# Token probabilities copied by ScalarE, and two steps of the next pair moved ahead on TensorE

## The chip, the cores and the metric

The kernel runs on one core of a Trainium2 chip. The metric is the device time of one execution in microseconds. TensorE is called PE here, VectorE DVE, ScalarE ACT, GpSimd POOL and SyncE SP, as in the profile; PEld is PE's load of stationary operands.

## What is computed

A cross attention block over 16 sequences of 128 tokens (width 320, 8 heads of 40). Three attentions follow one another: the tokens over 124 context rows, the channels of 4 further context rows over the tokens, and the result of the second over those 4 rows.

```python
enc, ca = ctx[:, :124], ctx[:, 124:]
hs     = mha(x @ Wq, enc @ Wk, enc @ Wv)                 # token attention
ca_q1  = einsum('btc,th->bch', ca, Wq_ca)[:, indices]    # 128 channels as queries
ca_hs1 = mha(ca_q1, x, x)                                # channel attention
ca_hs2 = mha(ca_hs1 @ Wq, ca @ Wk_ca, ca @ Wv_ca)        # over 4 tokens
out    = (hs + ca_hs2) @ Wout + b_out + x
```

## The kernel before

The 16 sequences go through in 8 pairs. Every engine has its own program, written out by hand, with a `body(at)` for a pair; the first and the last pair are variants (`at.kind` "first" and "last"), and the six between run as three turns of a loop of two pairs. Engines meet at semaphores only, and each engine takes its instructions strictly in the order written. Each pair has four units of scores: 0 and 1 are the channel attention of its two sequences, 2 and 3 the token attention. Unit 4 of a pair is unit 0 of the next, and it is begun inside the pair before.

PSUM is used as four sets of two banks: `scores`, `turned`, and the two rings `bank_a` (drained by ACT) and `bank_d` (drained by DVE).

The end of a pair, round which the change lies, goes so. PE weighs unit 2 (`weigh(at, 2)`, L1261: 8 heads, two matmuls each in the trace), turns the probabilities of unit 3 (`turn_probs`, L1232, 8 transposes into `turned`), computes the channel scores of unit 4 (`channel_scores`, L1194, lines L1198, 8 matmuls into `scores`; it needs `m_rows`, which DVE copies in `front` "MsT"), projects the values of the next pair ("V0" and "V1", L1076) and weighs unit 3. DVE copies the turned probabilities out (`turned_copy`, L850, two copies of 124x512), takes the maxima of unit 4 (`maxima`, L816), splits them into three bf16 parts (`split_max`, L823, four small instructions, the last at L838), and they are turned by PE (`turn_stack`, L1203) in the midst of the last weighing, after the seventh of its eight heads. DVE then puts the turned maxima into `ca_less` (`place`, L841, four copies), and the next pair begins on PE with `scores_turned` (L1210, L1214), which needs them. What follows on PE there, in order, is the rest of the channel attention and the projection of the pair before.

ACT does the exponentials of units 2 and 3 (`exps`, L620, L627, 8 with a sum each), then "QT01", and in the next body the rounded copies of x (`high_x`), of V0, of V1 and of the context, and then `exps_turned` (L612, L616: two exponentials of 128x512 out of `turned`). POOL subtracts the rounded copies of x and of the context (`low_inputs`, L459, instruction L465, three and two subtractions), widens `hs` of the second sequence (`twice(1)`, L497, L499), and builds `m_stack`. PE's `turn_hidden(at, 1)` of the next pair waits for `twice(1)`.

In the first pair DVE also splits a weight product; SP then issues 16 transfers of `vw_stack` (L404), and PE waits for them in the second pair (L1309).

After the loop, PE sums the projection of the last two sequences: `turn_last` (turns of `hs` into `scores`), `add_hidden` (L1312, eight matmuls, L1322) and `add_probs3` (L1304, one matmul, L1309), the latter from `turn_probs3` and ACT's `copy_probs3`. ACT and DVE split the turned `hs` into a high and a low part (`last_hidden`, L924), and DVE adds the residual (L937).

Of the kernel before, what the change touches and what calls it, by code (L numbers as in the profile page):

```python
# [10 lines left out]
ALU = mybir.AluOpType  # L11
# [4 lines left out]
HEADS = 8  # L16
# [123 lines left out]
def attention(nc, x, x_cols, x_heads, ctx_cols, ca_cols, ca_picked, Wq, WqT, Wk, Wv, Wq_ca, Wk_ca,  # L140
              Wv_ca, Wout, Wout_heads, masks_in, out):
    with ExitStack() as stack:
# [279 lines left out]
        def _(pool):  # L422
# [36 lines left out]
            def low_inputs(at):  # L459

                for src, parts, per, done in ((xT, xT_r, X_SPLIT, x_split),
                                              (ctxT, ctxT_r, CTX_SPLIT, ctx_split)):
                    pool.wait_ge(done, at.lin(per, per + 1))
                    for c in range(per - 1):
                        gp.tensor_tensor(parts[1][:, c, :], src[:, c, :], parts[0][:, c, :],  # L465
                                         ALU.subtract).then_inc(done, 1)
# [35 lines left out]
            def body(at):  # L502

                if at.kind != "last":
                    low_inputs(at)
                if at.kind != "first":
                    pool.wait_ge(d_drained, RING_D.ago(at, "PV3")[0] + 1)
                    twice(1)
                if at.kind != "last":
                    stack_m(at)  # L510
                pool.wait_ge(d_drained, RING_D.no(at, "PV2")[0] + 1)
                twice(0)
                if at.kind == "last":
                    pool.wait_ge(d_drained, RING_D.no(at, "PV3")[0] + 1)
                    twice(1)
# [5 lines left out]
        def _(act):  # L521
# [139 lines left out]

            def body(at):
# [19 lines left out]
                if more:  # L682
                    front(at, "QM")
                    front(at, "MT")
                    front(at, "XG")
                    exps3(at)
                exps(unit(at, 3), 1, KEYS)
                if not more:
                    exps3(at)
                if more:  # L690
                    front(at, "QT01")

# [5 lines left out]
            copy_probs3("epilogue")  # L698
# [3 lines left out]
        def _(dve):  # L702
# [147 lines left out]
            def turned_copy(n, keys):  # L850
                for half in range(2):
                    dve.wait_ge(turned_full, n * 2 + (half + 1))
                    copy(probsT[0:keys, 4 * half:4 * half + 4, :],
                         turned[half][0:keys, :].rearrange("k (h q) -> k h q", h=4)) \
                        .then_inc(turned_out, 1)

# [125 lines left out]
            def body(at):  # L982
# [24 lines left out]
                if more:  # L1007
                    norm(at, 1)
                    over_heads(at, 1)
                    softmax3_start(at)  # L1010
                turned_copy(unit(at, 2), KEYS)
                maxima(unit(at, 3), KEYS)
                if not more:
                    norm(at, 1)
                    over_heads(at, 1)
                    softmax3_start(at)
# [9 lines left out]
                turned_copy(unit(at, 3), KEYS)  # L1026
# [10 lines left out]
                if not more:  # L1037
                    softmax3_end(at)
# [8 lines left out]
        def _(pe):  # L1047
# [146 lines left out]
            def channel_scores(n, at, b):  # L1194

                for half in range(2):
                    for k in range(4):
# [63 lines left out]
            def weigh(at, k):  # L1261
# [3 lines left out]
                for h in range(HEADS):  # L1265
# [5 lines left out]
                    if k == 3 and h == HEADS - 2 and at.kind != "last":  # L1271
                        turn_stack(at.next(), 0)
# [90 lines left out]
            def body(at):  # L1363
# [42 lines left out]
                weigh(at, 2)  # L1406
                turn_probs(unit(at, 3), KEYS)
                if more:
                    got_d(at, "MsT")
                    channel_scores(unit(at, 4), at.next(), 0)  # L1410
# [4 lines left out]
                else:  # L1415

                    turn_last(0)
# [5 lines left out]
            add_hidden("epilogue", 0, dst, True, False)  # L1423
            turn_last(1)
            turn_probs3("epilogue")
            add_probs3("epilogue", 0, dst, start=False, stop=True).then_inc(d_filled, 1)
# [72 lines left out]
```

## Time and profile before

| | us |
|---|---|
| median of 3 runs | 267.26 |
| lowest, highest | 266.33, 269.22 |
| the profiled execution, its own time | 268.47 |
| its span, first to last instruction | 266.7 |
| busy PE / DVE / ACT / POOL | 229.2 / 197.3 / 117.0 / 54.6 |

The profile is of one execution. Its span is shorter than its time by 1.77 us, which lie around the first and the last instruction. In a timeline, instructions of one kind in a row stand as one line with their count; the idle time in square brackets is that of the engine just before, and behind it stands what ended it. The granted clock is TensorE's: 1.00 is 2.4 GHz and 0.50 is 1.2 GHz.

### The profile page before, as it was taken

The numbers are of one execution on the slowest core, as the hardware profiler recorded it, in microseconds if no ns is written. First come the engines' busy times: TensorE is split into PE (matmuls) and PEld (weight loads), VectorE is DVE, ScalarE is ACT, GpSimd is POOL, SyncE is SP. The second block draws the span as 40 slices with busy tenths as digits, with TensorE's granted clock in tenths as the row PEclk, the third lists the DMA queues.
The fourth block names the chain that finished last, engine by engine and source line by source line (L and its number), as shares of the span: only waits on it lengthen the run. The fifth ranks groups of instructions, "written<-read, shape, count | busy, mean of one in ns | idle before, by whom it ended". The sixth has DMA issues, their size and how long they took to land.

```text
span 266.7 us, 5765 instructions
## 1 busy us (share of the span) xinstructions
PE 229.2 (86%) x1802; PEld 200.1 (75%) x1802; DVE 197.3 (74%) x548; ACT 117.0 (44%) x422; POOL 54.6 (20%) x138
## 2 busy tenths in 40 slices
PE   0389599998299989998999979998999799987895
PEld 0289576988188968798779967995889588965794
DVE  2866957878365987598769885987789777976742
ACT  3236715162315634544462636264527552646401
POOL 3520260305000350035003410342033203000000
PEclk9999959999859998999799999997999999999957
DMA  7992230049804300350014101410061002001001
GB/s 232 262 281 83 55 95 5 2 99 215 137 25 143 89 2 0 104 152 1 0 56 153 43 0 54 150 48 0 30 167 55 0 25 74 0 2 49 1 2 49
DMA packets 12181, 19.61 MB, mean 74 GB/s; under 512 B 1462, under 2 KB 8470, under 8 KB 12166
## 3 DMA queue, kind: packets, MB, share of 16 engines
q1 hardware_dynamic: 11343, 18.30, 25.2%
q10 hardware_dynamic: 823, 1.11, 1.4%
q8 instruction: 8, 0.13, 0.2%
q14 instruction: 7, 0.06, 0.1%
HBM read 14.17 MB, written 2.62 MB: 63 GB/s over the span
## 4 chain that ended last, share of the span: by engine, by line
PE 35%; DVE 35%; ACT 11%; issue 9%; DMA 4%; SPq 4%; DVEq 1%; ACTq 0%
ACT probs L627 8%; DVE neg_max L819 7%; DVE k_blocks L799 4%; PE bank_d L1071 4%; SPq L404 4%; PE bank_d L1322 3%; DVE ca_less L706 3%; PE bank_a L1076 3%; PE scores L1226 3%; PE scores L1071 2%; PE bank_d L1122 2%; PE bank_d L1269 2%; PE turned L1214 2%; DVE scores L882 2%; PE bank_d L1076 2%
## 5 line engine op out<-in xcount | busy, mean ns | idle before, releaser
L627 ACT ACTIVATE probs<-scores,neg_max 128x124 f32<-128x124 f32 x128 | 44.6, 377 | 12.8 <-DVE neg_max L819 12.8
L819 DVE TENSOR_REDUCE neg_max<-scores 128x4 f32<-128x512 f32 (+1 forms) x64 | 40.7, 675 | 4.4 <-PE scores L1198 2.7
L1076 PE MATMUL bank_a<-xT_r,wq_r 128*120 128x256 f32 (+1 forms) x192 | 28.7, 302 | 11.2 <-DVE xT_r L734 11.2
L616 ACT ACTIVATE probsT<-turned 128x512 f32<-128x512 f32 x32 | 17.4, 594 | 46.4 <-PE turned L1214 46.4
L1076 PEld LDWEIGHTS bank_a<-xT_r,wq_r 128*120 128x120 f32 (+1 forms) x192 | 25.4, 193 | 12.7 <-issue 12.5
L1269 PE MATMUL bank_d<-v_sb,probsT 124*128 124x40 f32 x256 | 32.9, 286 | 0.0
L1269 PEld LDWEIGHTS bank_d<-v_sb,probsT 124*128 124x128 f32 x256 | 32.4, 201 | 0.0
L627 ACT ACTIVATION_READ_ACCUMULATOR probs<-scores,neg_max 128x1 f32 x128 | 28.1, 219 | 0.0
L1322 PE MATMUL bank_d<-wout_r,hsT_r 128*128 128x320 f32 x128 | 25.6, 344 | 0.0
L1226 PE MATMUL scores<-k_blocks,qT 120*128 120x372 f32 (+2 forms) x96 | 24.3, 390 | 0.0
L451 POOL TENSOR_TENSOR m_parts<-m,zeros 128x64 bf16<-128x64 f32 x7 | 2.3, 322 | 104.1 <-ACT m L523 104.1
L706 DVE COPY probsT<-turned 124x512 f32<-124x512 f32 x32 | 20.6, 683 | 2.7 <-PE turned L1071 2.6
L1322 PEld LDWEIGHTS bank_d<-wout_r,hsT_r 128*128 128x128 f32 x128 | 21.8, 212 | 0.1
L1226 PEld LDWEIGHTS scores<-k_blocks,qT 120*128 120x128 f32 x96 | 15.5, 200 | 7.0 <-DVE hsT_r L917 1.9
L499 POOL TENSOR_TENSOR hs<-hs,zeros 128x64 f32<-128x64 f32 x16 | 5.1, 320 | 69.3 <-DVE hs L874 69.3
L799 DVE TENSOR_SCALAR k_blocks<-bank_d,masks 120x248 f32<-120x248 f32 x48 | 19.1, 467 | 0.0
L706 DVE COPY ca_less<-scores 32x128 bf16<-32x128 bf16 x64 | 14.1, 220 | 6.2 <-PE scores L1071 5.5
L1076 PE MATMUL bank_d<-ctxT_r,wk_r 128*120 128x248 f32 (+1 forms) x120 | 18.1, 294 | 0.6 <-DVE g_blocks L976 0.5
L1071 PE MATMUL turned<-ident,probs 128*124 128x128 f32 x128 | 17.4, 279 | 0.7 <-ACT probs L627 0.7
L864 DVE RECIPROCAL recip<-bank_d 128x8 f32<-128x8 f32 x16 | 3.3, 207 | 19.6 <-PE bank_d L1071 19.3
L1214 PE MATMUL turned<-ca_less,m_rows 128*128 128x512 bf16 x32 | 11.9, 460 | 5.9 <-DVE ca_less L706 5.9
L1076 PEld LDWEIGHTS bank_d<-ctxT_r,wk_r 128*120 128x120 f32 (+1 forms) x120 | 15.9, 190 | 1.1 <-DVE g_blocks L976 0.8
(134 smaller groups left out, 427.0 us busy)
## 6 DMA issues: line engine op xcount, KB each, us to landing
xT<-in_x_cols SPq DMA_DIRECT2D x8, 384.0 KB, 4.3
x_h<-in_x_heads SPq DMA_DIRECT2D x8, 360.0 KB, 3.6
x_sb<-in_x SPq DMA_DIRECT2D x8, 320.0 KB, 3.2
vw_stack<-vw_part SPq DMA_DIRECT2D x16, 160.0 KB, 4.8
out<-out_sb SPq DMA_DIRECT2D x16, 160.0 KB, 1.8
ctxT<-in_ctx_cols SPq DMA_DIRECT2D x8, 256.0 KB, 4.3
wqT<-in_WqT ACTq DMA_DIRECT2D x1, 506.2 KB, 7.2
wq<-in_Wq ACTq DMA_DIRECT2D x1, 480.0 KB, 4.8
```

The costliest lines, as they stand in the source:

```text
L404: sp.dma_start(vw_stack[HT * slot:HT * slot + HT].bitcast(F32) .rearrange("p (n s) h -> p n s h", s=4)[:, :, r, :], vw_parts[part][HT * r: ...
L616: nc.scalar.activation(probsT[:, 4 * half:4 * half + 4, :], turned[half].rearrange("k (h q) -> k h q", h=4), ACT.Exp) \
L627: last = nc.scalar.activation(probs[:, h, 0:keys], scores[half][:, k * keys:(k + 1) * keys], ACT.Exp, bias=neg_max[:, h:h + 1], accum_out= ...
L706: return v.tensor_copy(dst, src)
L799: ins = v.tensor_scalar(k_blocks[:, c, j], src[0:KC, c * 2 * KEYS:(c + 1) * 2 * KEYS] .rearrange("p (b k) -> p b k", b=2), hmask[:, 0, j, ...
L819: v.tensor_reduce(neg_max[:, 4 * half:4 * half + 4], scores[half][:, 0:4 * keys].rearrange("q (h k) -> q h k", h=4), AX.X, ALU.max, negate ...
L1071: return nc.tensor.transpose(dst, src, (ident if eye is None else eye)[0:rows, 0:rows])
L1076: ins = mm(dst, stationary(w, half, c), moving(w, half, c), start=first and i == 0, stop=last and i == len(steps) - 1)
L1214: mm(turned[half][:, :], m_rows[:, b, half, :], ca_less[:, :, :].rearrange("p j q -> p (j q)"), start=True, stop=True) \
L1226: last = mm(scores[half][:, col:col + width], qT[0:rows, at.par, c, tok], keys[:, j:j + heads, b, :], start=True, stop=True)
L1269: last = mm(dst[:, h * D:(h + 1) * D], probsT[0:keys, h, :], v_sb[0:keys, at.par, b, h * D:(h + 1) * D], start=True, stop=True)
L1322: ins = mm(dst[:, 0:HID], hsT_r[half][:, b, c, :], wout_r[:, w, :], start=first and i == 0, stop=last and i == len(X_PASSES) - 1)
```

## The change

ACT copies the turned probabilities of units 2 and 3, in place of DVE. PE computes the channel scores of the next pair ahead of the turns of unit 3, each half behind the exponentials that read the same bank, and turns the stacked maxima after three heads of the last weighing in place of seven. POOL does the low part of x ahead of `twice(1)` and that of the context behind it. In the last pair DVE does the third softmax's first half ahead of the maxima of unit 3 and its second half right behind them; PE turns its result ahead of `turn_last(0)`, and the projection of the last but one sequence is closed before `turn_last(1)`.

```diff
@@ gpsimd
-            def low_inputs(at):
-                for src, parts, per, done in ((xT, xT_r, X_SPLIT, x_split),
-                                              (ctxT, ctxT_r, CTX_SPLIT, ctx_split)):
-                    ...
+            def low(at, src, parts, per, done):
+                pool.wait_ge(done, at.lin(per, per + 1))
+                for c in range(per - 1):
+                    gp.tensor_tensor(parts[1][:, c, :], src[:, c, :], parts[0][:, c, :],
+                                     ALU.subtract).then_inc(done, 1)
 body:
                 if at.kind != "last":
-                    low_inputs(at)
+                    low(at, xT, xT_r, X_SPLIT, x_split)
                 if at.kind != "first":
                     pool.wait_ge(d_drained, RING_D.ago(at, "PV3")[0] + 1)
                     twice(1)
                 if at.kind != "last":
+                    low(at, ctxT, ctxT_r, CTX_SPLIT, ctx_split)
                     stack_m(at)
@@ scalar
+            def copy_turned(n):
+                for half in range(2):
+                    act.wait_ge(turned_full, n * 2 + (half + 1))
+                    copy(probsT[0:KEYS, 4 * half:4 * half + 4, :],
+                         turned[half][0:KEYS, :].rearrange("k (h q) -> k h q", h=4)) \
+                        .then_inc(turned_out, 1)
 body:
                 copy_tiles(at, 1)
                 if more:
                     front(at, "QM")
+                copy_turned(unit(at, 2))
+                if more:
                     front(at, "MT")
                     front(at, "XG")
-                    exps3(at)
+                exps3(at)
                 exps(unit(at, 3), 1, KEYS)
+                if more:
+                    front(at, "QT01")
+                copy_turned(unit(at, 3))
                 if not more:
-                    exps3(at)
-                if more:
-                    front(at, "QT01")
+                    copy_probs3("epilogue")
             pairs(act, body)
...
-            copy_probs3("epilogue")
@@ vector
-            def turned_copy(n, keys):
-                ...
 body:
-                if more:
-                    norm(at, 1)
-                    over_heads(at, 1)
-                    softmax3_start(at)
-                turned_copy(unit(at, 2), KEYS)
+                norm(at, 1)
+                over_heads(at, 1)
+                softmax3_start(at)
                 maxima(unit(at, 3), KEYS)
                 if not more:
-                    norm(at, 1)
-                    over_heads(at, 1)
-                    softmax3_start(at)
+                    softmax3_end(at)
                 if more:
                     front(at, "KT01")
...
                 norm(at, 2)
-                turned_copy(unit(at, 3), KEYS)
                 if more:
                     maxima(unit(at, 4), S)
                     split_max(at.next(), 0)
...
                 norm(at, 3)
-                if not more:
-                    softmax3_end(at)
@@ tensor
-            def channel_scores(n, at, b):
+            def channel_scores(n, at, b, behind=None):
                 for half in range(2):
+                    if behind is not None:
+                        pe.wait_ge(exped, behind * 2 + (half + 1))
                     for k in range(4):
...
 weigh:
-                    if k == 3 and h == HEADS - 2 and at.kind != "last":
+                    if k == 3 and h == 2 and at.kind != "last":
                         turn_stack(at.next(), 0)
 body:
                 weigh(at, 2)
+                if more:
+                    got_d(at, "MsT")
+                    channel_scores(unit(at, 4), at.next(), 0, unit(at, 3))
                 turn_probs(unit(at, 3), KEYS)
                 if more:
-                    got_d(at, "MsT")
-                    channel_scores(unit(at, 4), at.next(), 0)
                     if first:
                         late(at, 3)
                     front(at, "V0")
                     front(at, "V1")
                 else:
+                    turn_probs3("epilogue")
                     turn_last(0)
                 weigh(at, 3)
             pairs(pe, body)
             dst = fill_d("epilogue", "out0")
-            add_hidden("epilogue", 0, dst, True, False)
+            add_probs3("epilogue", 0, dst, start=True, stop=False)
+            add_hidden("epilogue", 0, dst, False, True).then_inc(d_filled, 1)
             turn_last(1)
-            turn_probs3("epilogue")
-            add_probs3("epilogue", 0, dst, start=False, stop=True).then_inc(d_filled, 1)
```


## Rows read from the trace of the kernel before

**Rows 1.** Windows from one L1214 to the next: length, busy time by engine, mean granted clock, DMA.
```profile
99.15:127.12 27.97, 26.19 (x215) 22.93 (x216) 22.18 (x63) 13.54 (x50) 6.32 (x16) 0.93 0.21 62
127.12:154.97 27.85, 26.08 (x215) 22.75 (x215) 22.20 (x63) 13.52 (x50) 6.27 (x16) 0.95 0.19 60
154.97:181.79 26.82, 24.80 (x215) 21.88 (x216) 22.10 (x63) 13.40 (x50) 6.31 (x16) 0.99 0.21 63
181.79:209.65 27.86, 26.06 (x215) 22.74 (x216) 22.21 (x63) 13.49 (x50) 6.27 (x16) 0.95 0.21 60
```

**Rows 2.** Waits, whole span: engine, line, released by: total us, times, longest.
```profile
PE turned L1214 <- DVE ca_less L706: 5.9, 8, 0.8
...
PE bank_d L1309 <- DMA vw_stack<-vw_part: 4.7, 1, 4.7
...
PE scores L1071 <- DVE ca_stack L838: 2.5, 5, 0.5
```

**Rows 3.** Timeline, PE, end of pair 5: start, us, instruction [idle before <-released by].
```profile
196.94 1.38 PE L1076 MATMUL bank_d<-ctxT_r,wk_r 128*120 128x248 f32 x10
...
203.39 1.07 PE L1071 MATMUL turned<-ident,probs 128*124 128x128 f32 x8
204.29 0.61 PE L1198 MATMUL scores<-m_rows,ca_now 128*128 128x128 bf16 x8
204.71 1.71 PE L1076 MATMUL bank_a<-wv_r,ctxT_r 128*124 128x320 f32 x10
206.26 1.65 PE L1269 MATMUL bank_d<-v_sb,probsT 124*128 124x40 f32 x14
208.41 0.23 PE L1071 MATMUL scores<-ident,ca_stack 128*128 128x128 bf16 x1 [0.49 <-DVE ca_stack L838]
...
209.65 0.60 PE L1214 MATMUL turned<-ca_less,m_rows 128*128 128x512 bf16 x2 [0.81 <-DVE ca_less L706]
```

**Rows 4.** Timeline, DVE, the same stretch.
```profile
198.50 2.38 DVE L799 TENSOR_SCALAR k_blocks<-bank_d,masks 120x248 f32<-120x248 f32 x6
...
202.98 0.42 DVE L706 COPY m_rows<-bank_d 128x512 bf16<-128x512 bf16 x1
...
204.15 1.28 DVE L706 COPY probsT<-turned 124x512 f32<-124x512 f32 x2
205.35 1.28 DVE L819 TENSOR_REDUCE neg_max<-scores 128x4 f32<-128x512 f32 x2
...
207.63 0.63 DVE L838 TENSOR_TENSOR ca_stack<-max_rest,ca_stack 128x8 f32 x1
```

**Rows 5.** Timeline, DVE, end of pair 6: the same subtraction as the last row above.
```profile
234.49 0.20 DVE L838 TENSOR_TENSOR ca_stack<-max_rest,ca_stack 128x8 f32 x1
```

**Rows 6.** Timeline, ACT, end of pair 5.
```profile
203.36 0.90 ACT L523 ACTIVATE xT_r<-xT 128x768 fp32r<-128x768 f32 x1
...
210.08 1.09 ACT L616 ACTIVATE probsT<-turned 128x512 f32<-128x512 f32 x2 [2.66 <-PE turned L1214]
```

**Rows 7.** Timeline, POOL, end of pair 5.
```profile
207.49 1.41 POOL L465 TENSOR_TENSOR ctxT_r<-ctxT,ctxT_r 128x256 fp32r<-128x256 f32 x2 [0.77 <-ACT ctxT_r L523]
```

**Rows 8.** Window of 1 us at the start of pair 5.
```profile
182.00:183.00 1.00, 1.00 (x6) 0.53 (x5) 0.49 (x1) 0.56 (x2) 0.32 (x1) 0.50 0.00 0
```

**Rows 9.** Timeline, PE, the last pair and the end.
```profile
254.11 3.48 PE L1269 MATMUL bank_d<-v_sb,probsT 124*128 124x40 f32 x16
257.38 2.48 PE L1322 MATMUL bank_d<-wout_r,hsT_r 128*128 128x320 f32 x8
...
260.30 0.64 PE L1071 MATMUL bank_a<-ident,probs 128*128 128x128 f32 x2
261.40 0.90 PE L1309 MATMUL bank_d<-vw_stack,probs3T 128*128 128x320 f32 x2 [0.47 <-ACT probs3T L523]
```

**Rows 10.** Timeline, DVE, the last pair and the end.
```profile
247.73 1.29 DVE L706 COPY probsT<-turned 124x512 f32<-124x512 f32 x2 [2.43 <-PE turned L1071]
...
261.06 0.56 DVE L924 TENSOR_TENSOR hsT_r<-scores,hsT_r 128x384 fp32r<-128x384 f32 x1 [1.69 <-ACT hsT_r L523]
```

## What the change is predicted to do

> **What bounds the kernel now.** I read the windows from pair to pair first, then the waits, then the timelines of each engine at one seam between two pairs, then the clock and the end.
>
> The windows show four of the six middle pairs. TensorE (PE) is busy for all but 1.8 to 2.0 us of each, VectorE (DVE) for some 22 of 27 to 28 us, ScalarE (ACT) for half [rows 1]. So PE is the bound, and a change is worth what it takes out of PE's own stream. Pairs of the same 215 matmuls differ: 27.97, 27.85 and 27.86 us at a granted clock of 0.93 to 0.95, and 26.82 us at 0.99 [rows 1].
>
> The waits say where PE stands. It waits 5.9 us in all, in eight waits, for `ca_less`, and 2.5 us in five for the last step of `split_max` [rows 2]. The timeline puts them at the seam: after 14 of the 16 matmuls of the last weighing PE waits 0.49 us until the split maxima can be turned, and when the last two are done 0.81 us until they are placed [rows 3]. Seven of the eight waits for `ca_less` are seams of 0.81 us (7 x 0.81 = 5.67; the 0.2 us left is the eighth, inside the last pair). The first seam, between pairs 0 and 1, is worth nothing: right after it PE waits 4.7 us for `vw_stack` [rows 2], and the transfers come no sooner.
>
> DVE's timeline tells why the maxima come late. The channel scores stand behind the turns on PE [rows 3], and on DVE the maxima of unit 4 stand behind the two copies of the turned probabilities, which begin at 204.15 and take 1.28 us; `split_max` is done at 208.26 [rows 4].
>
> **The change part by part.** *The seam on PE.* The last matmul of unit 2 hands over at 203.39 [rows 3]. New order: channel scores to 203.81 (0.42, from 204.29 to 204.71), turns to 204.71 (0.90, from 203.39 to 204.29), values and the first weighing matmuls where they were, at 204.71 and 206.26 [rows 3]. Six matmuls at 1.65/14 = 0.118 us bring the turn of the maxima to 206.97, where it stood at 208.41. From that turn to L1214 it takes 1.24 us before (208.41 to 209.65) [rows 3], for the turn, the four copies of `place` and the semaphores; so L1214 could start at 208.21. PE's other ten matmuls end at about the same time (206.26 + 16 x 0.118 + the turn = 208.2), so they cover the placing; without that cover PE would wait the whole 1.24 us.
>
> Do the maxima come in time? DVE can begin them at 204.15, when the copies began, and not 205.35 [rows 4]; the scores are there from about 203.8. From the maxima's start to the end of L838 it took 2.91 us (205.35 to 208.26) [rows 4], so they are split at 207.06, 0.09 us after PE asks. Of these 2.91, 0.43 are the last subtraction's, 0.63 us where the same one takes 0.20 at the next seam [rows 5]; without that they are done at 206.63.
>
> Gain for one such seam: 209.65 - 208.21 = 1.44 us by this schedule, 1.30 by PE's two shown waits. For all: six seams that count, 6 x 0.81 + 2.5 = 7.4 us by the waits; I take this. The schedule's 1.44 at five seams and about 1.0 at the sixth (whose first wait is missing: only five are counted [rows 2]) make 8.2, the upper end. If at five seams DVE were held for one whole POOL subtraction of 0.70 us (1.41 for two [rows 7]), 3.5 us would be lost, so 3.9 is the lower.
>
> *The copies on ACT.* The trace has no such copy on ACT; nearest is the exponential of 128x512 out of the same banks, 1.09 us for two [rows 6], where DVE takes 1.28 [rows 4]. Those two ends bound it; I take 1.09. For unit 2 they lie beside PE's token scores. For unit 3 they start behind the first turns, some time after 204.3, and PE asks for them at 206.26. Behind them on ACT stand the copy of x (0.90), the values and the context, and then the exponentials that the next pair's PE needs. ACT is idle for 2.66 us before those, so its queue is empty at 207.42 [rows 6]; 1.09 later is 208.51, and they are due 0.43 us after L1214 (209.65 to 210.08), at 208.64. Hidden, by 0.13 us at worst. POOL gets x later for it; its `twice(1)` stands behind, but that waits for the seam's end anyhow. Putting the context's part behind `twice(1)` costs POOL nothing that PE asks for soon. No transfer is issued or moved by any of this; SP's queue is as it was.
>
> *The new waits.* PE now stops at `m_rows` and at the exponentials of unit 3 before the turns, with the turns, values and weighing queued behind. The exponentials are done before ACT's copy of x at 203.36 [rows 6], and the second half is asked for near 203.6. `m_rows` is the tight one. The two copies of unit 2 leave DVE, but it can't use their 1.28 us: `k_blocks` needs KT01, which PE ends at 198.32 (196.94 + 1.38) [rows 3], and DVE was there by 198.50 [rows 4]. So `m_rows` moves from 203.40 to 203.22 and PE asks at 203.39: 0.17 us to spare.
>
> *The clock.* In the pairs of 27.85 us and more the granted clock was 0.50, that is 1.2 GHz, at the start: the window at 182 shows it [rows 8], just after a seam where PE had waited 1.30 us of the last two. Against 26.82 this cost 1.15 + 1.03 + 1.04 = 3.2 us in three pairs [rows 1]. With the waits gone I expect PE to stay at 2.4 GHz there: 3.2 more. The fourth pair shown had the same waits ahead of it and a clock of 0.99 [rows 1], so the ends are 0 and 3.2. The Trainium skill (TensorE: Matmul & The Clock Gate, "A second HAM failure mode: psum-queue depth-cycling") tells of short idles between groups of matmuls that make the gate swing; that is of the kind seen here.
>
> *The end.* `turn_probs3` ahead of the last weighing costs 0.44 of PE's path (two turns at two thirds of the 0.64 shown, since they overlap), `add_probs3` ahead of `add_hidden` 0.45 (0.90 for two) [rows 9]. What it gives back: before, PE had both `add_probs3` between the turned `hs` and the last `add_hidden`, ending at 262.30 (261.40 + 0.90) [rows 9], where the low part of `hs` was ready at 261.62 [rows 10]: 0.68. Net +0.2. On DVE the copies of unit 2 (247.73 to 249.02 [rows 10]) give their place to the first half of the third softmax, so the maxima of unit 3 start as before. Its bounds: 0.9 lost, if nothing is given back, and 0.7 gained.
>
> Sum against the profiled execution's own time: 268.47 - 7.4 - 3.2 + 0.2 = 258.1 us. The median shown, 267.26, is 1.2 below that execution, so the measured gain against it would be nearer 9 than 10.
>
> **The rivals.**
> 1. *The clock still falls in three pairs*: 258.1 + 3.2 = 261.3. For it: falls came in some pairs and not in others with equal waits, so the waits alone don't decide.
> 2. *The clock stays up at the end too.* The last weighing took 3.48 us at the low clock, where 16 matmuls at 0.118 take 1.9: 1.6 us. `add_hidden` behind it, 2.48 [rows 9], would shrink by the same share, 1.1. Then 255.4. Against it: the wait for the last exponentials ahead of it is left as it is.
> 3. *DVE is late again*, at `m_rows` or at the split maxima. One POOL subtraction of 0.70 in DVE's way eats the 0.17 us at `m_rows` and leaves 0.53 at six seams, 3.2 us, or 3.5 at five for the maxima: 261.3 to 261.6. For it: L838 took 0.43 us longer at 207.63, while POOL's subtraction from 207.49 ran [rows 4, 7]; by the new order POOL's part of x would start at about 206.3 (turns, 1.09, 0.90), where L838 now comes. The Trainium skill (SBUF — State Buffer, "SBUF: two separate sides") says a DVE operation with two SBUF inputs and a POOL operation shut each other out for a whole instruction; by that rule the trace's 0.43 us is such a lock, and it moves with the order and isn't gone.
> 4. *Slower, or nothing gained: ACT's queue.* If the two copies overrun the 0.13 us, `exps_turned` and with it PE's first weighing come late at every seam. To eat the gain of 10.4 us at six seams, they must overrun by 1.7 each, so take 1.09 + 0.13 + 1.7 = 2.9 us for two; for 2.7 us slower than before, 0.45 more, 3.4, and 271. Against it: no row of ACT on 512 columns comes near. A partial overrun of 1.4 us gives about 266.
>
> **How the numbers follow.** The forecast 0.48, with its own range of 257 to 259.5; rival 1 0.15, rival 2 0.16, rival 3 0.11, rival 4 0.06 for about the same time and 0.04 for slower. Measurement can tell about 1% (2.7 us) from no change: faster 0.48 + 0.15 + 0.16 + 0.11 = 0.90, same 0.06, slower 0.04. The range runs from rival 2 to a little over rival 3, 255 to 262.3, and leaves rival 4 out and what lies past the ends.
>
> **What would show it.** At the seams: PE's waits for `ca_less` and for L838 down to 0.2 us or less, L1214 following the weighing at once; the pairs all near 25.4 us (26.82 - 1.4) at a clock of 0.99 or more; ACT's copies at 0.55 us apart; no PE wait at L1198 over 0.1 us. DVE's busy time down by 32 copies. The prediction is wrong if a new wait for DVE's `m_rows` or ACT's `probsT` stands at the seams, if windows at 0.50 stay in the loop, or if the last 30 us change by more than 1.

## The result, and the profile after

The changed kernel takes 254.09 us (median; 252.59 to 255.02) against 268.62 in the same comparison: a ratio of 0.9466, interval 0.943 to 0.9502. Faster, as forecast, and by about 4 us more than forecast: 258.1 was too high, and 254.09 lies under the low end of 255.0. The profiled execution took 253.74 us with a span of 251.9, against 268.47 and 266.7. Here and below, ratios and intervals are of executions within 1.5% of the fastest of their kernel, medians and ranges of all.

The windows of the same four pairs, from one L1211 to the next (the old L1214), columns as in [rows 1]:

```profile
98.97:124.22 25.25, 24.53 (x217) 21.79 (x216) 19.53 (x59) 15.35 (x54) 6.26 (x17) 1.00 0.23 68
124.22:149.49 25.27, 24.53 (x217) 21.78 (x216) 19.53 (x59) 15.35 (x54) 6.27 (x17) 1.00 0.21 66
149.49:174.74 25.25, 24.55 (x217) 21.79 (x216) 19.54 (x59) 15.36 (x54) 6.27 (x17) 1.00 0.20 67
174.74:200.00 25.26, 24.54 (x217) 21.80 (x217) 19.55 (x59) 15.35 (x54) 6.27 (x17) 1.00 0.22 66
```

All four are alike, at the full clock. DVE is busy for 19.5 us of each where it was 22, ACT for 15.4 where it was 13.5. PE's waits over the whole span, to set beside [rows 2]:

```profile
PE bank_d L1306 <- DMA vw_stack<-vw_part: 5.8, 1, 5.8
PE bank_d L1066 <- ACT by_tile L522: 4.4, 7, 1.5
...
PE bank_d L1319 <- DVE hsT_r L926: 1.0, 1, 1.0
```

Both waits of the seam are gone. What is left behind the start is `by_tile`, which was there before, a wait of 1.0 us for `hsT_r` at the very end, and the wait for the transfers. That one is 1.1 us longer, though PE comes to it no sooner (at 68.71 us, before at 68.49): the transfers end it 1.27 us later (74.47, before 73.20), since SP begins to issue them at 58.11 and not at 56.98. The end of one pair in the timelines, first PE, then DVE, ACT and POOL (answering [rows 3, 4, 6, 7]):

```profile
168.28 1.93 PE L1266 MATMUL bank_d<-v_sb,probsT 124*128 124x40 f32 x16
170.10 0.62 PE L1195 MATMUL scores<-m_rows,ca_now 128*128 128x128 bf16 x8
170.55 1.04 PE L1066 MATMUL turned<-ident,probs 128*124 128x128 f32 x8
171.35 1.71 PE L1071 MATMUL bank_a<-wv_r,ctxT_r 128*124 128x320 f32 x10
172.90 0.76 PE L1266 MATMUL bank_d<-v_sb,probsT 124*128 124x40 f32 x6
173.49 0.23 PE L1066 MATMUL scores<-ident,ca_stack 128*128 128x128 bf16 x1
173.56 1.26 PE L1266 MATMUL bank_d<-v_sb,probsT 124*128 124x40 f32 x10
174.74 0.61 PE L1211 MATMUL turned<-ca_less,m_rows 128*128 128x512 bf16 x2
...
169.53 0.43 DVE L715 COPY m_rows<-bank_d 128x512 bf16<-128x512 bf16 x1
...
170.71 1.28 DVE L828 TENSOR_REDUCE neg_max<-scores 128x4 f32<-128x512 f32 x2
172.12 0.19 DVE L715 CAST ca_stack<-neg_max 128x8 f32 x1
172.35 0.17 DVE L842 TENSOR_TENSOR max_rest<-neg_max,ca_stack 128x8 f32<-128x8 f32 x1
172.66 0.19 DVE L715 CAST ca_stack<-max_rest 128x8 f32 x1
172.99 0.20 DVE L847 TENSOR_TENSOR ca_stack<-max_rest,ca_stack 128x8 f32 x1
...
171.20 1.09 ACT L522 ACTIVATE probsT<-turned 124x512 f32<-124x512 f32 x2 [0.99 <-PE turned L1066]
...
175.16 1.09 ACT L615 ACTIVATE probsT<-turned 128x512 f32<-128x512 f32 x2 [0.97 <-PE turned L1211]
...
173.10 2.10 POOL L463 TENSOR_TENSOR xT_r<-xT,xT_r 128x256 fp32r<-128x256 f32 x3 [1.91 <-ACT xT_r L522]
```

The reader is to see that PE goes from weighing to L1211 without a gap; that `split_max` ends at 173.19, 0.30 us before PE turns it; that ACT still idles for 0.97 us before its exponentials; and that POOL's part of x begins at 173.10, in the very moment at which the last step of `split_max` runs out. That last coincidence decides several of the experiments.

The starts of some pairs, before and after, give the account:

```profile
77.47 1.08 PE L1214 MATMUL turned<-ca_less,m_rows 128*128 128x512 bf16 x2
...
236.07 0.60 PE L1214 MATMUL turned<-ca_less,m_rows 128*128 128x512 bf16 x2 [0.81 <-DVE ca_less L706]
```

```profile
78.73 1.08 PE L1211 MATMUL turned<-ca_less,m_rows 128*128 128x512 bf16 x2
98.97 0.60 PE L1211 MATMUL turned<-ca_less,m_rows 128*128 128x512 bf16 x2
...
225.27 0.61 PE L1211 MATMUL turned<-ca_less,m_rows 128*128 128x512 bf16 x2
```

| stretch (99.15 from [rows 1]) | before | after | difference | forecast |
|---|---|---|---|---|
| start to L1211 behind the transfers | 77.47 | 78.73 | +1.26 | 0 |
| from there over the first seam that counts | 21.68 | 20.24 | -1.44 | |
| five pairs with five seams | 136.92 | 126.30 | -10.62 | -10.6 with the row above |
| last pair and end | 30.63 | 26.63 | -4.00 | +0.2 |
| span | 266.7 | 251.9 | -14.8 | -10.4 |

In the five pairs 3.2 us are the three low starts of [rows 1] (pairs that begin at 1.2 GHz) and 7.4 the five seams; with the first, the six seams gave 8.84. The end shows what became of [rows 9]:

```profile
241.86 0.65 PE L1066 MATMUL turned<-ident,probs 128*124 128x128 f32 x4 [0.66 <-ACT probs L626]
242.35 0.38 PE L1066 MATMUL bank_a<-ident,probs 128*128 128x128 f32 x2
...
242.90 1.88 PE L1266 MATMUL bank_d<-v_sb,probsT 124*128 124x40 f32 x16
244.60 0.39 PE L1306 MATMUL bank_d<-vw_stack,probs3T 128*128 128x320 f32 x1
244.83 1.34 PE L1319 MATMUL bank_d<-wout_r,hsT_r 128*128 128x320 f32 x8
```

The last weighing takes 1.88 us where it took 3.48, `add_hidden` 1.34 where it took 2.48: the clock is at 2.4 GHz. The clock over the span in 40 slices, before and then after, tenths of full speed:

```profile
PEclk9999959999859998999799999997999999999957
```

```profile
PEclk9999986999986999999999999999999999999999
```

After, only the two falls of the first third are left: one in the start, one behind the wait for the transfers.

### The profile page after: what moved, and what is told of

Same layout as the page of the kernel before. It is cut to its first block, busy times and chain, and to the rows that moved or that the text cites. A ratio compares the mean times of both kernels' runs of the same rounds, so it can differ in the third digit from the quotient of the medians.

```text
span 251.9 us, 5766 instructions
## 1 busy us (share of the span) xinstructions
PE 219.6 (87%) x1802; PEld 192.9 (77%) x1802; DVE 177.5 (70%) x516; ACT 132.7 (53%) x454; POOL 53.9 (21%) x138
## 3 DMA queue, kind: packets, MB, share of 16 engines
q10 hardware_dynamic: 823, 1.11, 1.5%
## 4 chain that ended last, share of the span: by engine, by line
PE 59%; DVE 14%; ACT 10%; DMA 4%; SPq 4%; issue 4%; POOL 2%; ACTq 1%; DVEq 0%; POOLq 0%
PE bank_a L1071 10%; PE bank_d L1266 9%; ACT probs L626 8%; PE scores L1223 6%; PE turned L1066 5%; PE bank_d L1071 5%; PE bank_a L1153 4%; SPq L404 4%; PE bank_d L1066 4%; PE bank_d L1319 3%; PE bank_d L1117 3%; DVE neg_max L828 2%; DMA wca_t<-in_Wq_ca 2%; PE scores L1195 2%; DMA vw_stack<-vw_part 2%
## 5 line engine op out<-in xcount | busy, mean ns | idle before, releaser
L828 DVE TENSOR_REDUCE neg_max<-scores 128x4 f32<-128x512 f32 (+1 forms) x64 | 41.5, 677 | 4.6 <-PE scores L1223 3.4
L1266 PE MATMUL bank_d<-v_sb,probsT 124*128 124x40 f32 x256 | 30.6, 278 | 0.0
L1266 PEld LDWEIGHTS bank_d<-v_sb,probsT 124*128 124x128 f32 x256 | 30.4, 192 | 0.0
L1319 PE MATMUL bank_d<-wout_r,hsT_r 128*128 128x320 f32 x128 | 24.2, 330 | 1.0 <-DVE hsT_r L926 1.0
L522 ACT ACTIVATE probsT<-turned 124x512 f32<-124x512 f32 x32 | 17.5, 597 | 13.7 <-PE turned L1066 13.7
L1319 PEld LDWEIGHTS bank_d<-wout_r,hsT_r 128*128 128x128 f32 x128 | 20.3, 198 | 1.4 <-DVE hsT_r L926 1.3
L463 POOL TENSOR_TENSOR xT_r<-xT,xT_r 128x256 fp32r<-128x256 f32 x21 | 14.7, 729 | 11.5 <-ACT xT_r L522 11.4
```

What stands on the lines that cost most here:

```text
L522: return nc.scalar.activation(dst, src, ACT.Copy, scale=scale)
L828: v.tensor_reduce(neg_max[:, 4 * half:4 * half + 4], scores[half][:, 0:4 * keys].rearrange("q (h k) -> q h k", h=4), AX.X, ALU.max, negate ...
L1266: last = mm(dst[:, h * D:(h + 1) * D], probsT[0:keys, h, :], v_sb[0:keys, at.par, b, h * D:(h + 1) * D], start=True, stop=True)
L1319: ins = mm(dst[:, 0:HID], hsT_r[half][:, b, c, :], wout_r[:, w, :], start=first and i == 0, stop=last and i == len(X_PASSES) - 1)
```

## The experiments

The theory behind the forecast: the gain is PE's idle at the seams and the falls that follow it. Rivals: it comes from the end; or from one part of the change alone; or ACT has no room.

### End or seams

*end_only* keeps the loop of before and takes the new last pair and end; *seams_only* the reverse.

```diff
 end_only
-                copy_turned(unit(at, 2))
+                if not more:
+                    copy_turned(unit(at, 2))
 seams_only
+                if not more:
+                    turned_copy(unit(at, 2), KEYS)
```

> The last pair and the end as in the changed kernel, all other pairs as before. Changed against before, the stretch from the last pair's start to the last residual became 3.9 us shorter, and the low clock that stood there before is gone. Theory 1, the reordering of the end keeps the clock up or is worth it by itself: 264.5 to 265.5 against a before of 268.6, and the stretch from the last pair's L1211 to the end is near 24.4 us. Rival, the end's clock hangs on what the loop did ahead of it: the end's edits give -0.3 to +0.3 us, the time is that of before, and the stretch stays near 28.3 us with the granted clock at 0.50 in most of its second half.

> The loop and the first pair as in the changed kernel, the last pair and the end as before (there VectorE copies too). Theory 1 (the end's own reordering is what it gained): the loop's 12 us are there, the end's 3.9 are not: 258 us. Rival (the end's clock hangs on the loop): the clock is up in the last pair too, 254 to 254.8.

The rival of both expectations came. Measured: end_only 268.29 us, ratio 0.9985 (0.9939 to 1.003); seams_only 254.67, ratio 0.9524 (0.9473 to 0.9575). So the new order at the end is worth nothing that can be measured, and the loop nearly all. The clock of seams_only:

```profile
PEclk9999995999985999999999999999999999999999
```

Its end has the old order and no fall. From the last pair's start it took 26.9 us (225.98 to 252.9), the changed kernel 26.63, before 30.63: in these profiled executions some 3.7 of the end's 4.0 us are the clock, 0.3 the order.

### The loop's parts one by one

*copies_only*: the scores behind the turns and the turn after seven heads, as before, with ACT's copies, POOL's order and the new end. *order_only*: PE's new order, DVE copying in the loop. *late_turn* and *scores_behind* undo one line each of the changed kernel:

```diff
 late_turn
-                    if k == 3 and h == 2 and at.kind != "last":
+                    if k == 3 and h == 6 and at.kind != "last":
 scores_behind
-                if more:
-                    got_d(at, "MsT")
-                    channel_scores(unit(at, 4), at.next(), 0, unit(at, 3))
                 turn_probs(unit(at, 3), KEYS)
                 if more:
+                    got_d(at, "MsT")
+                    channel_scores(unit(at, 4), at.next(), 0)
```

> ScalarE copies the turned probabilities (and POOL's order is the new one, the end is new), but the channel scores stand behind the turns and the maxima are turned after seven heads, as before. Theory 2, a seam is set by the latest of PE's order and VectorE's queue: the maxima start 0.7 us sooner, so PE's wait for L838 (0.49) goes and its wait of 0.81 for the placing stays: 0.5 us at five seams, 2 to 3 us in the loop without the clock, and falls of the clock remain possible. Rival, VectorE's load is what set the pair: 7 us or more in the loop.

> PE's new order and the early turn of the maxima (and POOL's order and the end as in the changed kernel), but VectorE copies the turned probabilities in the loop. Theory 2: the copies now wait for turns that are 0.42 us later and the maxima stand behind them, split some 1.3 us after PE asks at the third head; the ten matmuls left cover the placing, so the seam gains 0 to 0.3 us and PE's one wait is 1.2 to 1.5 us for the last step of split_max: 0 to 2 us in the loop. Rival, the early turn alone is worth the placing's 0.81: 5 us in the loop.

> The changed kernel with one thing undone: the stacked maxima are turned after seven heads again. The maxima are split long before, so PE's wait for L838's step stays away; the placing (1.24 us from the turn to L1211) has two matmuls to cover it and not ten, so PE waits 0.81 us again at each seam: 6 x 0.85, some 5 us more than the changed kernel's 254.1 by the seams alone, 259. Theory 3, a seam's wait lets the clock fall: low windows are back at some seams, 2 to 4 us more, 261 to 263. Rival, the falls had another cause: 259, no window at 0.50 between 85 and 250 us.

> The changed kernel with one thing undone: the channel scores stand behind the turns of unit 3 again. Theory 2 (a seam is set by the latest of three): the scores come 0.9 us later, the maxima start at about 0.5 us later than in the changed kernel and are split 0.1 to 0.6 us after PE asks at the third head: 1 to 3 us more than 254.1, 255 to 257, as a wait of PE for the last step of split_max. Rival, the scores' place is what made the gain: 5 us or more.

| kernel | us | ratio to before | new wait of PE at a seam |
|---|---|---|---|
| copies_only | 269.5 | 1.0038 (0.9996 to 1.0079) | 0.7 for the split, 0.81 for `ca_less` |
| order_only | 273.3 | 1.022 (1.0171 to 1.0269) | 1.4 for the split |
| late_turn | 260.03 | 0.9711 (0.9654 to 0.9769) | 1.04 for `ca_less` |
| scores_behind | 271.71 | 1.0166 (1.0106 to 1.0227) | 1.5 for the split |

ACT's copies without the early scores and the early turn gain nothing, and order_only and scores_behind, each the changed kernel with one part missing in its loop, are 2.2 and 1.7% slower than before. late_turn keeps over half of the gain, at 260.03 us between the 259 and the 261 to 263 expected: of five pairs one has a low start (27.11 us at a clock of 0.94), the others take 26.14 to 26.17 at 1.00. In order_only the cause of the wait is plain: DVE does two copies before the maxima, and PE comes to the turn early (the seam in the timelines of PE and DVE):

```profile
155.92 0.23 PE L1079 MATMUL scores<-ident,ca_stack 128*128 128x128 bf16 x1 [1.36 <-DVE ca_stack L849]
...
152.10 1.29 DVE L717 COPY probsT<-turned 124x512 f32<-124x512 f32 x2 [0.41 <-PE turned L1079]
153.31 1.28 DVE L830 TENSOR_REDUCE neg_max<-scores 128x4 f32<-128x512 f32 x2
```

The wait was expected, the loss was not: a gain of 0 to 2 us in the loop was expected, and order_only is 4.5 slower than before. Its five pairs all lie at a clock of 0.91 to 0.94 and take 27.87 to 28.81 us.

scores_behind was the larger miss: 255 to 257 expected, 271.71 measured. Its seam in the timelines of PE, DVE and POOL:

```profile
184.11 0.23 PE L1066 MATMUL scores<-ident,ca_stack 128*128 128x128 bf16 x1 [1.55 <-DVE ca_stack L847]
...
180.26 1.29 DVE L828 TENSOR_REDUCE neg_max<-scores 128x4 f32<-128x512 f32 x2 [0.58 <-PE scores L1195]
181.69 0.57 DVE L715 CAST ca_stack<-neg_max 128x8 f32 x1
182.30 0.64 DVE L842 TENSOR_TENSOR max_rest<-neg_max,ca_stack 128x8 f32<-128x8 f32 x1
183.07 0.55 DVE L715 CAST ca_stack<-max_rest 128x8 f32 x1
183.77 0.19 DVE L847 TENSOR_TENSOR ca_stack<-max_rest,ca_stack 128x8 f32 x1
...
181.49 2.09 POOL L463 TENSOR_TENSOR xT_r<-xT,xT_r 128x256 fp32r<-128x256 f32 x3 [1.42 <-ACT xT_r L522]
```

Three steps of `split_max` take 0.57, 0.64 and 0.55 us in place of 0.19, 0.17 and 0.19, exactly while POOL's three subtractions of 0.70 run; the fourth, behind them, is normal. copies_only shows the same: 0.58, 0.64 and 0.55 us. What ACT's copies alone would gain without that was not run.

### Is it POOL that holds DVE?

*behind_x_late* is scores_behind with POOL's part of x behind the context's; *behind_x_wait* is scores_behind with one wait more on POOL; *swap_x_late* is the late part of x in the best version (below).

```diff
 behind_x_late
-                    low(at, xT, xT_r, X_SPLIT, x_split)
 ...
                     low(at, ctxT, ctxT_r, CTX_SPLIT, ctx_split)
+                    low(at, xT, xT_r, X_SPLIT, x_split)
 behind_x_wait
+                    pool.wait_ge(max_split, at.lin(8, 4))
                     low(at, xT, xT_r, X_SPLIT, x_split)
```

> The changed kernel with the channel scores behind the turns, as in the run that took 271.71 us, and besides with POOL's part of x moved from ahead of twice(1) to behind the context's part. If the 1.5 us that PE waited for L847 at each seam came from POOL's subtraction of x (2.09 us) holding DVE's split_max, the steps of split_max go back from 0.57, 0.64 and 0.55 us to 0.17 to 0.20 each, some 1.2 us of the 1.5 go, no fall of the clock is left in the loop, and the time is 257 to 261 us. If it was the order on PE alone, the wait stays above 1 us at each seam and the time stays at 269 to 272.

> The changed kernel with the turns of unit 2 ahead of turn_tiles(1) on PE (251.24 us in its run) and with POOL's part of x behind the context's part. In the changed kernel split_max ends as POOL's part of x begins, 0.1 us apart. If nothing but split_max minds that part, the time stays within 1 us of 251.2 and no instruction of split_max takes over 0.3 us. If x's low part is then late for the projections of the pair behind, PE waits for x_split there and the time is 253 to 257.

> The changed kernel with the channel scores behind the turns (271.71 us in its run, with split_max held at 0.57, 0.64 and 0.55 us by POOL's subtraction of x), and POOL begins that subtraction only when split_max has ended; nothing else is moved. In the run with POOL's part of x behind the context's, the first split_max of a pair went back to 0.18 us a step, but the second, 5 us later, was held instead, and PE waited 1.1 us there. Theory: the lock alone made the late order slow. Then both split_max run at 0.17 to 0.20 us a step (the first step of the second may still be caught by the context's part), PE waits some 0.33 us at each seam, a pair takes 25.5 to 25.8 us and the whole 255.5 to 258. Rival: the late scores themselves cost it, PE still waits over 0.8 us a seam, and the time is 263 or more.

behind_x_late took 263.83 us, ratio 0.9787 (0.9694 to 0.9879). Each pair has two splits, some 5 us apart. The first was freed, and the lock moved to the second (timelines of DVE and POOL):

```profile
178.60 0.18 DVE L714 CAST ca_stack<-neg_max 128x8 f32 x1
...
183.58 0.74 DVE L714 CAST ca_stack<-neg_max 128x8 f32 x1
184.35 0.65 DVE L841 TENSOR_TENSOR max_rest<-neg_max,ca_stack 128x8 f32<-128x8 f32 x1
185.14 0.55 DVE L714 CAST ca_stack<-max_rest 128x8 f32 x1
...
183.55 2.10 POOL L463 TENSOR_TENSOR xT_r<-xT,xT_r 128x256 fp32r<-128x256 f32 x3
```

swap_x_late made the best version slow in the same way, with the same three durations at the second split: a pair takes 25.82 us at the full clock where swap's takes 24.59. The whole took 261.48 us (255.14 to 263.56) against 251.24: one of its six executions took 255.14 at a mean clock of 0.978, the other five 260.62 or more at 0.931 to 0.944; in the profile of one of the five the clock falls in the last 16 us. "Nothing but `split_max` minds that part" held, but it was the other `split_max`. behind_x_wait keeps POOL out of both:

```profile
176.31 0.19 DVE L716 CAST ca_stack<-neg_max 128x8 f32 x1
...
181.29 0.17 DVE L716 CAST ca_stack<-neg_max 128x8 f32 x1
...
177.54 2.10 POOL L463 TENSOR_TENSOR xT_r<-xT,xT_r 128x256 fp32r<-128x256 f32 x3 [2.85 <-DVE ca_stack L848]
```

It took 258.15 us, ratio 0.9583 (0.9491 to 0.9674), 13.6 us less than scores_behind by one wait on an engine that has time; PE's wait for the split fell from 1.5 to 0.33 us a seam, and a pair takes 25.77 us (101.43 to 127.20). That is the theory's, 0.15 us above its time. So it is shown that POOL's subtraction holds `split_max`, and that this made the late order slow; with it out of the way the late scores themselves cost 0.5 us a pair (25.77 - 25.26).

The Trainium skill (SBUF — State Buffer, "SBUF: two separate sides") describes the port pair that VectorE and GpSimd share as a lock held for a whole instruction and not as a shared bandwidth. The trace agrees: three small operations are held one after the other, 0.18 us becoming 0.55 to 0.74, while POOL's three take 2.09 us as ever.

### Has ACT room, and POOL?

*double_copy* lets ACT make each copy twice; *pool_old* puts both of POOL's parts ahead of `twice(1)` again.

```diff
 double_copy
+                    copy(spare[0:KEYS, 4 * half:4 * half + 4, :], turned[half] ...)
                     copy(probsT[0:KEYS, 4 * half:4 * half + 4, :], turned[half] ...)
```

> The changed kernel with each of ACT's copies of the turned probabilities made twice, first into a spare tile: four copies more in each pair, 0.55 to 0.60 us each, two of them at the seam. ACT is idle for 0.97 us ahead of its exponentials of the turned channel scores in the changed kernel. If that is the spare time, some 0.15 to 0.25 us of the 1.15 are left over at each seam, and the time is 254 to 257 us. If only 0.13 us are spare, as the prediction had it at worst, about 1 us is lost at each of six seams or more and the time is 260 us or over. PE also waits for the copies themselves ahead of the last weighing if they come later than the values that it projects meanwhile: then a wait at L1266 shows it.

> The changed kernel with both of POOL's parts, that of x and that of the context, ahead of twice(1), as before the change. Theory: POOL has room, twice(1) is asked for late, and the time is 253 to 256 us. Rival: twice(1) then comes some 1.4 us later (the context's two subtractions) and PE's turn of the second hidden tile waits for it, up to 1.4 us in each of six pairs: 258 to 263.

double_copy took 257.49 us, ratio 0.9599 (0.9534 to 0.9664). Its pairs take 25.52 us (126.50 to 152.03 by L1214): four copies more cost 0.27 us a pair. They do not cost it at the seam: the exponentials that follow them on ACT begin 0.43 us behind L1214 (126.93), in the changed kernel 0.42 behind L1211, so two copies more just fit into the 0.97. But x is rounded later, POOL's parts come later, and that of the context catches the first step of the second split (DVE and POOL):

```profile
129.04 0.60 DVE L718 CAST ca_stack<-neg_max 128x8 f32 x1
...
128.19 1.41 POOL L464 TENSOR_TENSOR ctxT_r<-ctxT,ctxT_r 128x256 fp32r<-128x256 f32 x2
```

That step takes 0.18 us in the changed kernel, and PE turns the second maxima 4.16 us behind L1214 where it took 3.91. The rest of the difference lies ahead of the loop, where pair 2 starts at 101.00 in place of 98.97; 1.67 of these 2.03 us are there in the first 30 us, ahead of the first copy. pool_old took 254.64, ratio 0.9507 (0.9444 to 0.9569), with pairs of 25.26 us: POOL's part of the change is worth nothing that can be measured.

### The clock, and a better version

*filled* is the kernel before with 12 useless matmuls at each seam where PE waits for `ca_less`; *filled_end* adds 22 and 10 at the two waits of the last pair. *swap* is the changed kernel with two lines of PE's exchanged.

```diff
 filled
+                if not first:
+                    for i in range(12):
+                        mm(turned[0][:, 0:S], ident16[:], m_rows[:, 0, 0, :], start=True, stop=True)
                 scores_turned(at, 0)
 swap
+                turn_probs(unit(at, 2), KEYS)
                 turn_tiles(at, 1)
-                turn_probs(unit(at, 2), KEYS)
```

> The kernel before, with twelve matmuls of no use (128x128, bf16, into a free bank, 0.67 us) put into each seam just ahead of L1214, where PE waits 0.81 us for the placing. Nothing else changes and PE still starts the next pair when the maxima are placed. Theory 3, the clock falls at the seams because PE stands idle there: windows at 0.50 in the loop become fewer and the time falls by 2 to 5 us against before, 264 to 267. Rival, idle time at the seams is not what lets the clock fall: the time stays within 1 us of before or grows (where the clock is low the twelve take 1.3 us), 268.5 to 270, and the falls are as many.

> The kernel before with the 12 useless matmuls ahead of L1214 at each seam, as in the run of that kind, and besides 22 such matmuls in the last pair where PE waits 1.47 us for by_tile, and 10 ahead of the second half of the last turns, where it waits 0.66 us. Nothing useful is moved or left out. Theory: PE's standing idle is what brings the clock down, in the end as at the seams; then no window of the last 30 us is at 0.50, the mean clock of all executions is 0.97 or more, and the time is 262 to 263.5 in each (the single execution of the earlier run without a fall in the end took 262.8). Rival: the fall in the end hangs on something else, and executions at a clock of 0.955 to 0.961 and 265 to 268 us come as often as they did there, three of four.

> The changed kernel with the turns of unit 2's probabilities put ahead of turn_tiles of unit 1 on PE. In the changed kernel PE waits 0.47 us for ScalarE's by_tile in six pairs and 1.47 in the last, while half of unit 2's exponentials are done. Theory 4, PE's own stream is all that is left as the bound: 6 x 0.47 = 2.8 and about 0.9 in the last pair are gained, 250.4 us. Rival, VectorE's third softmax behind turn_tiles becomes late: ScalarE's exps3 and all exponentials of unit 3 wait for it, and the time is 254 or more.

filled took 265.69 us, ratio 0.9897 (0.9811 to 0.9982), and filled_end 265.49, ratio 0.9858 (0.9774 to 0.9943): 1.0 and 1.4% faster than before, by intervals that just leave out 1. In filled_end's windows from pair to pair no low start is left in the loop:

```profile
99.22:126.04 26.82, 25.54 (x228) 22.55 (x228) 22.08 (x63) 13.39 (x50) 6.32 (x16) 1.00 0.22 65
126.04:152.86 26.82, 25.48 (x230) 22.49 (x228) 22.10 (x63) 13.39 (x50) 6.28 (x16) 1.00 0.19 63
```

The same useful work with its waits as late as before, but with the 0.81 us filled (the 0.49 us for the split are left idle), brings each pair to 26.82, the length of the one pair without a fall [rows 1]. filled's profile shows the same, 26.80 to 26.84. So PE's idle at the seams is what brings the clock to 1.2 GHz there, as the Trainium skill (TensorE: Matmul & The Clock Gate, "A second HAM failure mode: psum-queue depth-cycling") says of short idles between groups of matmuls; here 1.3 us of idle per seam brought it in three of four pairs shown, at 1.0 to 1.15 us each. Which seams fall is open: the fourth of these pairs had the same waits and no fall, a single wait of 1.04 us brought one in five pairs of late_turn, and one of 1.06 us none in five of behind_x_late.

At the end it stays open. In filled_end's profile the last 30 us are at the full clock, but of its five executions two ran at a mean clock of 0.973 and 0.974 (261.63 and 263.86 us) and three at 0.961 to 0.968 (265.5 to 265.7), where 0.97 was expected of all. An execution without a profile does not show where its lower clock lay, so filling the idle of the last pair does not settle it. Nor does a loop without falls keep the end's clock up: filled's profile has none in its loop, yet behind the old wait of 0.67 us for the last exponentials its turns take 1.02 us (from 252.00) where the changed kernel's take 0.65; in swap_x_late's, with the new end, they take 1.11 behind a wait of 0.73.

swap beats both kernels: 251.24 us (248.44 to 251.74), ratio 0.9394 (0.934 to 0.9448). PE waited 0.47 to 0.49 us for `by_tile` in five pairs (the expectation has six) and 1.47 in the last; with the turns of unit 2 in between these are gone, only the one of 0.5 in the start is left, and the last pair has 1.2 us of new waits for exponentials. One of its pairs:

```profile
146.38:170.97 24.59, 24.11 (x214) 21.80 (x215) 19.39 (x58) 15.24 (x54) 6.26 (x17) 1.00 0.21 68
```

## Why the prediction was right or wrong

**The mechanism of the seam: right.** Both waits went. The turn of the maxima to the next pair's start takes 1.25 us (173.49 to 174.74) where 1.24 was forecast, and the ten matmuls left cover it. ACT's two copies take 1.09, as by the nearest row of ACT.

**The size of the seams: too small, by the choice between two values.** Forecast 7.4 by the idle shown, with the schedule's 8.2 kept as the upper end; measured 8.84. The schedule was the better working: it counted all that PE had between two marks, where the waits of the profile are only the time in which nothing ran. Its 1.44 came out as 1.44 at the first seam, and as 1.57 at the one shown with no fall before (26.82 - 25.25). From the scores' start to the next pair's start the schedule had 4.82 us, and it took 4.64 (170.10 to 174.74): the six matmuls 0.59 us (172.90 to 173.49) in place of 0.71, as the 0.118 came from 14 matmuls with the last one's drain in the sum, and the turns 0.80 (170.55 to 171.35) in place of 0.90.

**The clock in the loop: right**, 3.2 us, and filled and filled_end show that PE's idle is its cause.

**The end: the step that failed.** The prediction gave +0.2 there and set rival 2 aside with 0.16, "against it: the wait for the last exponentials ahead of it is left as it is". The wait is left as it is, 0.66 us, and the clock stayed up all the same: -4.0, where rival 2 had -2.7 + 0.2. The prediction named this itself as what would show it wrong, a change of over 1 us in the last 30. The fault was to take it from one profiled execution that this wait brings the low clock. The falls shown at the end do start right behind it, but the wait does not decide: seams_only has the old end, wait and all, without the fall; end_only has the new end, and in its profile no fall behind that wait, but five at the seams of its old loop, and it is no faster. The order put there, which the prediction priced at 0.2 lost, was worth some 0.3 gained. Why the end's clock stayed up is open: the loop's change alone kept it up in seams_only, but filled and swap_x_late fall at the end without any fall in their loops.

**What took 1.3 back.** The start is 1.26 us later in the profiled execution, of which nothing was forecast. 0.75 of it is there at the first projection of the context's keys (27.90, before 27.15), ahead of anything that the change moves; in the other kernels, which leave that part alone too, it begins anywhere from 26.74 to 29.57. So that much is no effect of what the change moves; the cause of the rest is open. The sum of the terms: 258.1 - 1.44 (seams) - 4.2 (end) + 1.26 = 253.7, the profiled execution's own time of 253.74.

**The new waits: right.** `m_rows` is copied by 169.96, PE begins the scores at 170.10 as the weighing before them runs out, and no wait for it is listed.

**Rival 3, the lock: real, and missed by 0.1 us.** It was put at 0.11 with 261.5, and the place given was right, POOL's part of x near the last step of `split_max`. In the changed kernel POOL begins at 173.10 and DVE's last step at 172.99, so DVE comes first. With the scores back behind the turns it costs 1.2 us a seam, and the falls on top. That, with POOL as it stands, copies and early scores pay only together follows: the copies to ACT make POOL's part of x later, so that it meets the split; the early scores take the split out of its way; and without the copies off DVE the split can't be early. The early turn of the maxima pays on top, 5.9 us (260.03 - 254.09).

**Rival 4, ACT's queue: no.** 0.97 us were to spare where the prediction had 0.13 at worst, and in double_copy two copies more fit into them.

**The low end.** 255.0 was rival 2's 255.4 and a little. It had rival 2 or larger seams, not both; both came.

## What to carry to other kernels

Cost a moved step by rebuilding the schedule between two marks of the bounding engine; the idle that the profile shows there was too low here. When a part of a change loses alone, look at what small VectorE operations cost while GpSimd runs: in scores_behind one wait on an engine with time to spare was worth 13.6 us. A low clock seen in one execution does not belong to the wait that stands before it until a kernel without that wait, or with it filled, says so.

## What the runs showed of the hardware

- VectorE operations on 128x8 elements, 0.17 to 0.20 us each, took 0.55 to 0.74 us each while GpSimd's subtractions from SBUF (0.70 us each) ran; GpSimd was not slowed (2.09 and 2.10 us for three). Casts with one input were held as the subtraction with two was; the maxima of 128x512, read from PSUM, were not (two took 1.28 us from 205.35 in the kernel before, while GpSimd's three ran from 204.59 to 206.72).
- 32 copies of 124x512 from PSUM kept ScalarE busy for 17.5 us where they kept VectorE busy for 20.6; one took 0.597 and 0.683 us on the mean, neighbours overlapping.
- Useless matmuls in PE's idle time, which move no work, made a kernel faster: ratios of 0.9897 (0.9811 to 0.9982) and 0.9858 (0.9774 to 0.9943).
